# The scale of the weight units moved from VectorE to GpSimd, and the reciprocal moved between maximum and shift

**Profiler page.** One profiled execution on the slowest core, in us unless ns is written; L12 is line 12 of the kernel. 1 busy time (PEld: TensorE's weight loads), 2 busy tenths in 40 slices (PEclk: granted clock), 3 DMA queues, 4 the chain that ended last, 5 costly groups with the idle time before them and its releaser, 6 DMA issues.

```text
span 1076.1 us, 19421 instructions
## 1 busy us (share of the span) xinstructions
PE 1008.0 (94%) x6372; PEld 535.9 (50%) x6372; DVE 909.7 (85%) x1544; ACT 533.2 (50%) x947; POOL 465.2 (43%) x659
## 2 busy tenths in 40 slices
PE   3878999999999797999999999999999999999998
PEld 3655555555555443444444444444444444444444
DVE  6889999999999768878888888888788878887867
ACT  4768888888888443333433343334333433343221
POOL 3668888878888433222222232233223222322120
PEclk9889999999999998999999999999999999999999
DMA  7766777777774211322232223222322232223213
GB/s 237 127 119 152 170 157 161 156 150 168 152 167 101 46 20 37 70 59 58 46 73 56 56 46 73 65 47 46 73 66 46 47 72 66 46 54 66 66 37 84
DMA packets 278867, 95.22 MB, mean 88 GB/s; under 512 B 262555, under 2 KB 265243, under 8 KB 278837
## 3 DMA queue, kind: packets, MB, share of 16 engines
q1 hardware_dynamic: 277925, 94.59, 41.1%
q10 hardware_dynamic: 912, 0.25, 0.1%
HBM read 21.71 MB, written 8.39 MB: 28 GB/s over the span
## 4 chain that ended last, share of the span: by engine, by line
PE 61%; DVE 1%; ACT 1%; POOL 1%; issue 0%; DMA 0%; SPq 0%; ACTq 0%; DVEq 0%; POOLq 0%
PE down_ps L1684 21%; PE up_ps L1661 20%; PE gate_ps L1661 20%; PE late_ps L1701 1%; DMA hTl<-h_l 0%; DVE h_neg L1500 0%; ACT squares L1346 0%; ACT z L1352 0%; DVE z_x L1456 0%; DVE h_x L1494 0%; POOL f_rstd L1293 0%; SPq L1247 0%; ACT h_h L1381 0%; ACT row L1342 0%; DVE z_amax L1442 0%
## 5 line engine op out<-in xcount | busy, mean ns | idle before, releaser
L1306 POOL TENSOR_TENSOR h_q<-h_neg,h_nscale 128x768 f32<-128x768 f32 (+1 forms) x62 | 99.8, 1610 | 323.4 <-DVE h_neg L1500 323.4
L1661 PE MATMUL gate_ps<-Fh,zTh 128*128 128x512 f16 (+1 forms) x384 | 139.4, 363 | 3.4 <-ACT silu L1369 2.3
L1369 ACT ACTIVATE silu<-gate_ps 128x512 f32<-128x512 f32 (+1 forms) x96 | 53.5, 557 | 178.5 <-PE gate_ps L1661 178.4
L1661 PE MATMUL up_ps<-Fh,zTh 128*128 128x512 f16 (+1 forms) x384 | 139.4, 363 | 2.1 <-DVE h L1477 2.1
L1661 PE MATMUL up_ps<-Fh,zTl 128*128 128x512 f16 (+1 forms) x384 | 139.4, 363 | 0.0
L1661 PE MATMUL gate_ps<-Fl,zTh 128*128 128x512 f16 (+1 forms) x384 | 139.4, 363 | 0.0
L1661 PE MATMUL gate_ps<-Fh,zTl 128*128 128x512 f16 (+1 forms) x384 | 139.4, 363 | 0.0
L1661 PE MATMUL up_ps<-Fl,zTh 128*128 128x512 f16 (+1 forms) x384 | 139.4, 363 | 0.0
L1477 DVE SCALAR_TENSOR_TENSOR h<-up_ps,silu 128x512 f32<-128x512 f32 (+1 forms) x96 | 62.1, 647 | 87.7 <-PE up_ps L1661 86.7
L1684 PE MATMUL down_ps<-Fh,hTh 128*128 128x512 f16 x341 | 130.0, 381 | 4.1 <-DMA hTl<-h_l 4.1
L1684 PE MATMUL down_ps<-Fl,hTh 128*128 128x512 f16 x341 | 130.0, 381 | 0.0
(11 more groups left out here) (222 smaller groups left out, 2484.6 us busy)
## 6 DMA issues: line engine op xcount, KB each, us to landing
w_raw<-in_units SPq DMA_DIRECT2D x33, 256.0 KB, 2.7
X<-in_x SPq DMA_DIRECT2D x32, 256.0 KB, 3.1
out_x<-X SPq DMA_DIRECT2D x32, 256.0 KB, 2.3
X<-in_Wk SPq DMA_DIRECT2D x2, 512.0 KB, 8.0
X<-in_Wq SPq DMA_DIRECT2D x2, 512.0 KB, 9.6
X<-in_Wv SPq DMA_DIRECT2D x1, 1024.0 KB, 10.6
X<-in_Wo SPq DMA_DIRECT2D x1, 1024.0 KB, 11.1
queries<-q_row SPq DMA_TRANSPOSE x64, 3.3
```

What stands on the lines that cost most here:

```text
L1306: nc.gpsimd.tensor_tensor(blocks(h_q[:, halves[i]]), blocks(h_neg[:, halves[i]]), block_scalars(h_nscale[:, half_blocks[i]], half_blocks[i ...
L1369: nc.scalar.activation(silu[:, i, 0:width(c)], gate_ps[i][:, 0:width(c)], ACT.Silu, scale=1 / (X_SCALE * W_SCALE)).then_inc(S["silu"], 1)
L1661: last = nc.tensor.matmul(dst[:, 0:width(c)].rearrange("p (u n) -> p u n", n=P), x[:, a, at], w[:, units + first:units + first + count, k, :],
```

**Timings so far.**

- median of 3 runs: 1077.76 us (1077.31 to 1077.9)
- profiled execution: 1077.89 us, span 1076.1 us
- busy: TensorE, VectorE, ScalarE, GpSimd: 94%, 85%, 50%, 43% of the span
- mean granted TensorE clock: 0.986 of full speed

**Reference program.**

```python
scale = jnp.max(jnp.abs(xb), axis=-1, keepdims=True) / 6.0
scale = jnp.maximum(scale, jnp.float32(1e-12))
xn = xb / scale
idx = jnp.searchsorted(_MID, jnp.abs(xn))
q = _GRID[idx] * jnp.sign(xn) * scale
...
gate = fp4_linear(x, w_gate)
y = fp4_linear(x, w_up)
h = jax.nn.silu(gate) * y
return fp4_linear(h, w_down)
```

**Patch.** The scale of unit t + 2 is no longer made by VectorE at the end of its step t, but by GpSimd at the end of its own step t, right behind the product that finishes unit t + 1. VectorE takes the reciprocal one step later, between the first maximum and the first shift of the softmax. Units 0 to 2 are scaled and inverted by VectorE at their old places.

```diff
-            def weight_round(u, a, rstd_of=None):
+            def weight_round(u, a, rstd_of=None, scale_of_next=False):
...
                 wait_past(pool, wT_lo, u)
+                if scale_of_next:
+                    pool.wait_ge(w_amax_done, u + 2)
                 nc.gpsimd.tensor_tensor(blocks(w_q[:]), blocks(w_x[:]), block_scalars(w_out[:, a, :], WBLK), ALU.mult).then_inc(w_q_done, 1)
+                if scale_of_next:
+                    nc.gpsimd.tensor_scalar(w_scale[:], w_amax[:], 1 / 6, 1e-12, ALU.mult, ALU.max).then_inc(w_scale_done, 1)
...
-                weight_round(t + 1, 1 - a, t + 3 if norm else None)
+                weight_round(t + 1, 1 - a, t + 3 if norm else None, past(t, 1) and (not isinstance(t, int) or t + 2 <= TILES))
...
                 p_low(t - 1, 1)
                 softmax_max(t, 0)
+                if past(t, 2):
+                    weight_inverse(t + 1, 1 - a)
                 softmax_shift(t, 0)
...
                 weight_amax(t + 2, a, j + 1)
-                weight_scale(t + 2)
-                weight_inverse(t + 2, a)
```

**Predicted.** VectorE and GpSimd, each about 9.6 us a tile and waiting on each other, were to bound attention at 9.65 us; 0.33 us gained over about 30 tiles, 10 us, less 1 us for losses, gave 1069 us, range 1062 to 1079.

**Effect.** The edit cost 1.3% of the run time.

The changed kernel took 1092.07 us (median of 4 runs, 1091.45 to 1092.82) against 1077.83 us for the kernel before: 14.2 us slower, a ratio of 1.0133 with a 95% interval of 1.0116 to 1.0151. The profiled execution has a span of 1089.4 us, 13.3 us more than before.

The account below looks back on a forecast made before the run.

Parts of the forecast that it names:

- GpSimd alone would need about 9.6 us: Attention stage, per tile: GpSimd gains a 0.30 us scale and a 0.45 us reciprocal wait, absorbed by 1.13 us of existing waits.
- the chain scale, reciprocal, quotient: GpSimd's new sequence through VectorE in attention: would use up 0.75 us of its waits a tile, leaving about 0.38.
- a tile of 9.98 us: Attention stage: time of one tile before the change, taken as the distance between two scales on VectorE.
- the savings: VectorE, attention stage: low half of the probabilities starts 0.6 us earlier a tile; some 0.25 us given back between maximum and shift.
- The price of the scale on VectorE: Attention stage: the scale holds VectorE from 243.09 to 243.80, 0.71 us a tile, which disappears from its place.
- VectorE alone would need about 9.6 us: Attention stage, per tile: 9.98 us less 0.6 gained plus 0.25 given back on VectorE.
- About 30 tiles: Attention stage: number of tiles that would each gain 0.33 us, 10 us in all.
- The other side: Attention stage slower: GpSimd's closed chain limits, 0.1 to 0.2 us more a tile, about 1082 us; chance of slower 0.12.

**Why the prediction was wrong.**

The forecast was 1069 us, a gain of 9 us, with a range of 1062 to 1079; the kernel took 1092.07 us.

**The main cause.** GpSimd became the limit. With the scale behind its last product, and the quotient behind VectorE's reciprocal of that scale, GpSimd's work of one tile feeds its work of the next without slack. The chain is 8.75 us of old work, 0.32 us of scale, 0.59 us until the quotient and 0.87 us of collisions with VectorE, 10.5 us together, where a tile took 9.88 us before. With the scale made ahead of the product, so that the way through VectorE lies beside it, the kernel took 1075.16 us. With the two colliding VectorE operations cut to a column it took 1076.7 us. With one more GpSimd operation of 0.30 us in each tile it took 1098.05 us. Either of the first two brings a tile to 9.7 or 9.8 us; there another limit holds. The collisions alone are not the cause: with the reciprocal moved and the scale left on VectorE, GpSimd's instructions grew by 0.88 us a tile too, and the kernel took 1075.3 us. Nor is the chain alone: without the 0.87 us of collisions it would by this sum be 9.66 us, shorter than a tile before. The closed chain takes GpSimd's slack, and then the collisions cost their full time. That split is read from the row lengths; no run changed the collisions and nothing else.

**The step that failed: "GpSimd alone would need about 9.6 us".** The forecast added the chain scale, reciprocal, quotient to GpSimd's turn and let GpSimd's 1.13 us of waits a tile take it up. The form of the chain was right, and those waits, for the absolute values and the squares, did end. The size of the chain was not right. The scale was put at 0.30 us and measured 0.32; the way to the quotient at 0.45 us and measured 0.59; the collisions at nothing and measured 2 x 0.43 = 0.87 us. The residual (1.284 us before) and the variance (0.190 us) were taken at their old lengths, although the change moved them in time against VectorE. The timeline of the kernel before, and the row of VectorE's operation in its lines view, 150 to 300 us:

```profile
246.35 1.29 POOL L430 TENSOR_TENSOR X<-gated,X 128x512 f32 x1
...
247.47 0.72 DVE L765 TENSOR_TENSOR zTh<-xn,zTh 128x512 f16<-128x512 f32 x1
```
```profile
L765 DVE TENSOR_TENSOR zTh<-xn,zTh 128x512 f16<-128x512 f32 x15 | 12.7, 846 | 0.0
```

Before, VectorE came second, and its operation took 0.85 us in the mean instead of 0.68. After, the residual starts just behind it, and GpSimd pays.

A smaller slip: the forecast counted from a tile of 9.98 us, which is the longer of two that alternate (9.98 and 9.77); the mean of ten is 9.88. Its sizes of 9.6 are about 0.1 us too long for that reason; the savings, which are differences, are not touched.

**The price of the scale on VectorE.** The forecast read the scale as holding VectorE for 0.71 us; most of that was a wait for GpSimd's subtraction. With only the reciprocal moved and the scale left on VectorE, the scale took 0.21 us in the mean and the kernel 1075.3 us, as much as with the scale on GpSimd at the better place (1075.16 us). So the gain could be had without giving GpSimd anything.

**"VectorE alone would need about 9.6 us".** The three kernels that were freed of GpSimd's chain (scale ahead of the product, reciprocal moved alone, two VectorE operations cut) ran at 9.71 to 9.78 us a tile. That this is near 9.6 is luck: VectorE's work did not fill those tiles. With the reciprocal moved alone VectorE still stood 14.3 us in 150 us, some 0.9 us a tile, and with 1.06 us taken off its work the tile stayed at 9.73 us. In all three, VectorE's maximum waits 9 to 11 us in 150 us for the scores, which wait for the transposed queries. That this wait sets the 9.7 us is not tested, and TensorE, busy for 183 to 184 of 200 us there, is not ruled out.

**About 30 tiles.** The stage lost 13.6 us, which is 21 times 0.64 us and not 30 times. The first tiles and the last lie outside the steady loop, and three tiles around 225 us lost almost nothing. In one of them VectorE waited 1.48 us for ScalarE before the change; the three took 31.13 us before (reciprocals from 202.90 to 234.03) and 31.25 us after (the same units, 210.25 to 241.50).

**The other side.** The strongest way to a slower kernel was put as: the wait for squares stays, GpSimd's chain becomes the limit, VectorE stands at its reciprocal every tile, 1082 us. The limit and the standing came (8.6 us in 12 times), the wait for squares did not stay, and the time was 10 us too low: it allowed 0.1 to 0.2 us more a tile where 0.64 came, as it too left out the collisions.

**What to carry to other kernels.**

Before an operation is moved to an engine because it has idle time, follow the chain that the move closes: a producer at the end of an engine's turn, a step on another engine, and a consumer at the start of the next turn take all slack out of the first engine. Put the producer ahead of that engine's last long operation, and the step on the other engine lies beside it. Price the instructions that the move shifts in time against the other engine, and not only the one that is moved. Compare an operation's duration with the same shape elsewhere in the trace before it is taken as a saving, and expect collisions between VectorE and GpSimd to change sides when their phase changes.

**What the runs showed of the hardware.**

Where two engines wait on each other once a tile, a collision can come in every tile or in none. Over 100 to 300 us all 19 residuals of the changed kernel took 1.644 to 1.808 us, and all 20 of before 1.274 to 1.295 us: not one in between. With the reciprocal moved alone all 20 took 1.63 to 1.83 us. With one more small GpSimd operation ahead of them all 18 took 1.26 to 1.28 us, and the small operation just ahead of the residual took 0.73 us instead of 0.30.

A duration in the profile can contain the time that the instruction is held up by the other engine, and no wait is listed for it. The 128x1 variance of 0.19 us showed as 0.62 us in the mean with no idle time ahead, and VectorE's 128x32 scale of 0.18 to 0.21 us as 0.68 us. In the feed-forward stage the same 128x32 operation of VectorE took 0.18 us already in the trace of the kernel before:

```profile
379.67 0.18 DVE L1446 TENSOR_SCALAR z_scale<-z_amax 128x32 f32<-128x32 f32 x1
```

That row was there to be read before the change was priced.
